# Order of VectorE's work in the last stage of a fused cross-attention kernel: first maxima, last sums, one wait

### What does this kernel compute?

```python
x = x + _attention(layer_norm(x), layer_norm(x), a1_*)      # 32 x 128 x 160
x = x + _attention(layer_norm(x), context, a2_*)            # context 32 x 128 x 256
x = _geglu_ff(layer_norm(x), w1, b1, w2, b2) + x

q = split_heads(x @ Wq.T)                                   # 20 heads of 8
out_text = softmax(q @ k.T / sqrt(8)) @ v                   # k, v from context[:, :77]
out_ip = softmax(q @ k_ip.T / sqrt(8)) @ v_ip               # k_ip, v_ip from context[:, 77:]
x = (merge(out_text) + merge(out_ip)) @ Wo.T + bo + x
```

### What was edited?

On VectorE, the maxima of round 0 are taken behind `hidden(1, 3)` and so ahead of the last gated tile, `hidden(1, 4)` (FT is 5). Round 0's shift goes ahead of the second half of the feed-forward's residual. The inversion of the last batch's sums goes ahead of the third batch's residual. On TensorE, the last batch's spread no longer waits for the third batch's residual (`x3_done`); its output product, which writes the bank that this residual reads, has that wait now.

```diff
             def spread_sums(b):
                 pe.wait_ge(r1_done, b + 1)
-                if b >= 1:
+                if 1 <= b < B - 1:
                     pe.wait_ge(x3_done, b)
-                else:
+                elif b == 0:
                     pe.wait_ge(qT1_done, len(QGROUPS))
...
             def y1_product(b):
                 if b < B - 1:
                     pe.wait_ge(o1_done, b + 1)
+                else:
+                    pe.wait_ge(x3_done, b)
...
                 if t == 1:
                     for b in range(2):
                         query_lows(b)
-            window_maxima(0)
+                if t == FT - 2:
+                    window_maxima(0)
+            shift(0)
             add_residual(2, [1])
-            shift(0)
             for r in range(1, ROUNDS + LAG1_V):
...
+            sums_inverted(B - 1)
             result(B - 2)
-            sums_inverted(B - 1)
             attended_last()
             result(B - 1)
```

### What did one profiled run look like?

The page is one execution under the profiler, slowest core; times in us unless marked ns, Lnnn a source line. Parts: engine busy times, 40 slices in busy tenths (PEclk is TensorE's granted clock), DMA queues, the critical chain, the costliest instruction groups (busy, mean ns, idle before and its releaser), DMA issues.

```text
span 237.7 us, 5411 instructions; the slowest of 8 cores (233.6 to 237.7 us)
## 1 busy us (share of the span) xinstructions
PE 225.7 (95%) x1990; PEld 191.5 (81%) x1990; DVE 138.2 (58%) x299; ACT 145.8 (61%) x485; POOL 133.2 (56%) x148
## 2 busy tenths in 40 slices
PE   5799999999999999999999999999999998899993
PEld 3477898889899988787888999887888895778882
DVE  1827776574656558356536374463672349988813
ACT  2348788794969523678838365482364456897750
POOL 0285599558798854026944806062735999913110
PEclk9999999999999999999999999999999999999999
DMA  5879958701916003000010000000000000000000
GB/s 109 177 166 249 242 153 223 249 5 31 250 33 180 3 0 124 3 1 0 6 40 3 0 3 0 3 1 0 20 0 1 3 0 0 3 0 17 3 19 28
DMA packets 11004, 13.94 MB, mean 59 GB/s; under 512 B 993, under 2 KB 7778, under 8 KB 10978
## 3 DMA queue, kind: packets, MB, share of 16 engines
q1 hardware_dynamic: 10832, 13.53, 21.6%
q10 hardware_dynamic: 146, 0.07, 0.1%
HBM read 13.27 MB, written 0.33 MB: 57 GB/s over the span
## 4 chain that ended last, share of the span: by engine, by line
PE 81%; DVE 6%; POOL 5%; ACT 3%; DMA 2%; issue 1%; SPq 0%; POOLq 0%; DVEq 0%; ACTq 0%
PE pAB L728 23%; PE pS L728 15%; PE pY L728 13%; PE pO L728 10%; PE pT_ L728 7%; PE pO L858 3%; PE pT_ L858 3%; DMA xc<-in_x 2%; PE pT_ L1111 2%; PE pY L1111 1%; POOL q_rest L372 1%; POOL prob L399 1%; POOL q_lo L372 1%; ACT prob L540 1%; DVE nmx L1280 1%
## 5 line engine op out<-in xcount | busy, mean ns | idle before, releaser
L399 POOL TENSOR_TENSOR prob<-prob,rden 128x512 f32<-128x512 f32 x40 | 41.0, 1040 | 50.7 <-DVE rden L1288 50.2
L540 ACT ACTIVATE prob<-pAB,nmx 128x128 f32<-128x128 f32 x80 | 28.2, 378 | 6.5 <-DVE nmx L1280 6.5
L540 ACT ACTIVATE prob<-pS,nmx 128x128 f32<-128x128 f32 x80 | 28.5, 425 | 0.0
L540 ACT ACTIVATION_READ_ACCUMULATOR prob<-pS,nmx 128x1 f32 x80 | 21.3, 266 | 0.0
L1280 DVE TENSOR_REDUCE nmx<-pAB 128x4 f32<-128x512 f32 x20 | 12.9, 686 | 9.6 <-PE pAB L728 9.6
L540 ACT ACTIVATION_READ_ACCUMULATOR prob<-pAB,nmx 128x1 f32 x80 | 17.3, 217 | 0.0
L1275 DVE COPY kT<-pAB 128x512 f32<-128x512 f32 x10 | 6.9, 692 | 15.5 <-PE pAB L728 15.5
L689 ACT ACTIVATE prob<-prob 128x1024 f32<-128x1024 f32 x10 | 10.6, 1061 | 6.7 <-DVE prob L1438 6.7
L531 ACT ACTIVATE pT<-pO 128x512 f32<-128x512 f32 x10 | 6.0, 604 | 13.6 <-PE pO L858 13.6
L1275 DVE COPY kT<-pS 128x512 f32<-128x512 f32 x9 | 6.2, 690 | 12.8 <-PE pS L728 12.6
L531 ACT ACTIVATE vz<-pO 128x512 f32<-128x512 f32 x10 | 6.0, 598 | 11.9 <-PE pO L858 11.9
(11 more groups left out here) (303 smaller groups left out, 690.1 us busy)
## 6 DMA issues: line engine op xcount, KB each, us to landing
staging<-in_k SPq DMA_DIRECT2D x5, 320.0 KB, 4.2
staging<-in_v SPq DMA_DIRECT2D x4, 320.0 KB, 3.6
staging<-in_q SPq DMA_DIRECT2D x3, 320.0 KB, 6.5
strA<-in_wo SPq DMA_DIRECT2D x1, 800.0 KB, 8.9
strB<-in_wo SPq DMA_DIRECT2D x1, 800.0 KB, 7.6
staging<-in_q_rest SPq DMA_DIRECT2D x3, 240.0 KB, 6.4
row<-in_rows SPq DMA_DIRECT2D x1, 640.0 KB, 10.0
staging<-in_w SPq DMA_DIRECT2D x2, 320.0 KB, 3.1
```

The source lines that it names most:

```text
L399: pool.tensor_tensor(v, v, rden[:, u % 2, hh, :].unsqueeze(2).broadcast_to([P, B, N]), ALU.mult).then_inc(norm_done, 1)
L540: last = nc.scalar.activation(prob[:, u % 2, hh, b * N:(b + 1) * N], duo[u % 2][hh][:, b * N:(b + 1) * N], ACT.Exp, bias=nmx[:, u % 2, hh, ...
```

### How long did it take before?

| | |
|---|---|
| time, median of 3 runs | 239.94 us (lowest 238.97) |
| the profiled execution: time, span | 239.51 us, 237.7 us |
| spans of the 8 cores | 233.6 to 237.7 us |
| granted TensorE clock | 1.00 of full speed (0.986 on one core) |
| busy share, PE / DVE / ACT / POOL | 95% / 58% / 61% / 56% |
| chain that ended last, PE / DVE / POOL / ACT | 81% / 6% / 5% / 3% |

### What happened to the run time?

The edit saved 1.0% of the run time.

| | before | after |
|---|---|---|
| time, median | 239.53 us (4 runs, lowest 238.97) | 236.72 us (4 runs, 236.44 to 237.48) |
| ratio of the times | | 0.9895, 95% interval 0.9856 to 0.9934 |
| the profiled execution: time, span | 239.51 us, 237.7 us | 236.65 us, 234.9 us |
| head: start of round 0's scores to the query transposes behind the query lows | 11.30 to 11.31 us on all 8 cores | 10.11 to 10.13 us |
| middle: from there to the start of the third batch's output product | 26.70 to 26.72 us | 26.70 to 26.72 us |

The kernel is about 1% faster. One of the before runs took 272.06 us in a disturbed state, and the ratio leaves it out.

What follows compares the result with a forecast made beforehand. VectorE's queue was to bound 195 to 204 us, TensorE the time from 204, and the last batch's serial steps the time after 231. Sum: 239.94 - 1.05 (head) - 1.25 (tail) = 237.6 us, range 236.4 to 239.0.

Steps and rivals of the forecast that it cites:

- VectorE paces the head: Last stage, 195 to 204 us: VectorE's queue was taken as the limit, so time saved there carries through; no separate size.
- The first maxima in the idle time: Head: round 0's maxima run while VectorE idles, second maxima start about 1.1 us earlier; counted 0.9 to 1.1 us saved.
- The late gated tile does not hold the product: Head: the last gated tile starts about 0.2 us late, unnoticed because TensorE uses it only at 195.49, behind query transposes.
- The tail, 1.25 us: Kernel's end: last inversion runs beside the third batch's projection, last spread starts at 231.95 instead of 233.21; 1.25 us saved.
- The way to the other side: Rival: maxima delay gated tile and residual, queries pace 196 to 204; head gains 0.3, stores absorb tail; 240.2 us, chance unstated.

### Why was the prediction right, and where it was off?

The kernel became 2.5 us faster (ratio 0.9895, interval 0.9856 to 0.9934), and the main cause is order alone. The instructions are the same (VectorE has 299 with 138.2 us of busy time before and after), and two stretches became shorter. The head, from the first scores of the last stage to the query transposes that follow VectorE's query lows, lost 1.20 us (11.31 to 10.11). The tail, from the third batch's output product to the last residual, lost 1.22 us (4.56 to 3.34). Between them 26.70 us are unchanged on every core. With the head's moves alone the kernel took 237.99 us and with the tail's alone 237.96, beside 239.27 before.

- **VectorE paces the head.** The prediction took VectorE's list for the limit from 195 to 204 us. That held up to round 1's shift, at 200.4: with one more maximum put ahead of round 1's, 0.71 us of VectorE's time, the head grew by 0.71 and the last stage's work behind it came 0.71 later. From there to 204 it did not hold. The chain that ended last goes through ScalarE, from round 1's exponential at 200.41 to its last query copy at 203.10, and VectorE idles 0.36 us ahead of its query lows. This cost the forecast nothing, as all of it hangs on the shift that came earlier.
- **The first maxima in the idle time, 1.1 us.** Round 0's maxima were to run in the time that VectorE idled ahead of the last gated tile, and with them all up to the second maxima, those of round 1, was to come earlier. The second maxima started 1.19 us earlier, the term was sized 0.9 to 1.1, and 1.05 went into the sum. The idle time ahead of the gated tile gave just that, 1.46 - 0.41 = 1.05. The rest, which the prediction did not see, is a wait of about 0.1 us of the residual for TensorE's last feed-forward product; with only the shift moved ahead of the residual, the head lost this part alone (0.15). The gated tile came only 0.14 late, not 0.2, and the residual not 0.1 later but at the same point to 0.02.
- **What the prediction left unsaid: the maxima alone win nothing.** It took the head's gain as one sum and never priced the two moves apart. With only the maxima ahead of the gated tile the head stayed at 11.31 us: VectorE then idled 1.09 us ahead of the residual, which waits for TensorE, with the ready shift behind it. With only the shift ahead of the residual it was 11.16. With both it was 10.11. The first move shifts the gap to the place ahead of the residual, the second fills it with the 1.2 us shift. The Trainium skill says of such a list (PSUM — Partial Sum Buffer, section "Engine vs sequencer instructions") that the queues of ScalarE, VectorE and GpSimd are strict FIFO. The trace agrees: with the maxima alone moved, the shift's inputs had stood since 194.8 and it started at 196.64, behind the residual of 196.23.
- **The late gated tile does not hold the product.** Right. TensorE used it 2.71 us behind the first scores (195.04 - 192.33), against 2.72 before (195.49 - 192.77), straight behind its query transposes.
- **The tail, 1.25 us.** Measured 1.22, and the mechanism is the predicted one. The inversion of the last sums runs beside the third batch's output product instead of behind it and the residual. The place of the inversion alone gave 0.80 and the moved wait 0.42: with the spread still waiting for the third batch's residual the stretch took 3.76 us instead of 3.34. The prediction put both into one number. The spread over the heads came 1.28 us earlier, counted from the third batch's product (2.43 to 1.15), and not all of it arrived: the last product, which has the moved wait now, started 0.15 behind the first multiplication instead of 0.05.
- **The way to the other side,** in which the maxima hold the gated tile and the residual, and the queries pace 196 to 204 us, fell: the residual came no later with the whole change, and with the shift alone moved, when the residual and with it the input transposes came 1.06 us later, the head still became 0.15 shorter. The stores took nothing back: the span ends 2.4 us behind the last residual's start, before and after.
- **The predicted time, 237.6, was 0.9 over the measured 236.72.** Most of that is the start of the sum and not its differences. The sum started from 239.94, and eight later runs of the same kernel had a median of 239.27 and none above 239.55: 0.67 us of the 0.9. The differences, 2.30 predicted and 2.42 measured, give another 0.12. From 239.27, with the measured 2.42, the sum gives 236.85.

### What carries over to other kernels?

When an engine with an ordered list idles ahead of an item, look also at the next item that waits: filling the first gap pays only if the work behind the next wait can go ahead of it too, so price the moves together and on the same landmark (here 0.00 and 0.15 us alone, 1.20 together). At the end of a kernel, put the operation that starts the longest remaining chain ahead of one that only feeds a store, and let each wait stand before the instruction that truly needs it (0.80 and 0.42 us here). A list can look full and still wait: compare the distance of two starts with that of the same pair elsewhere (1.31 against 1.20 us here). Measure such moves between two landmarks of one core: they agreed to 0.02 us over eight cores, while the whole times of one kernel scattered by 0.6 to 1.0 and the start of the stage by 4 us from core to core.

### What did the runs show of the hardware?

Handing over from VectorE to TensorE did not cost the same each time. The spread started 0.05 us behind the inversion's end, by the timeline of before (232.21 + 0.95 to 233.21), and 0.14 behind the residual's end in the run that kept the old wait (230.90 + 0.33 to 231.37). TensorE's weight loads of that run, with the idle time ahead of them:

```profile
231.34 0.30 PEld L728 LDWEIGHTS pAB<-V,spread 128*128 128x128 f32 x2 [0.79 <-DVE V L1449]
```

The profile names the inversion as releaser though it had ended at 230.81. The load started 0.11 behind the residual, which is the other wait ahead of it. The last output product shows the same difference. Before it has one wait, and starts 0.05 behind the first multiplication:

```profile
233.81 0.29 DVE L1455 TENSOR_TENSOR V<-V,pAB 128x128 f32<-128x128 f32 x1 [0.65 <-ACT V L699]
234.15 1.08 PE L728 MATMUL pY<-staging,V 128*128 128x160 f32 x6
```

After, it has the moved wait ahead of its own, already met at 230.65 by the third batch's residual, and starts 0.15 behind the multiplication:

```profile
230.88 0.29 DVE L1457 TENSOR_TENSOR V<-V,pAB 128x128 f32<-128x128 f32 x1 [0.23 <-ACT V L699]
231.32 1.05 PE L728 MATMUL pY<-staging,V 128*128 128x160 f32 x6
```

In these traces the slow hand-overs, 0.14 to 0.15, are those in which the wait met last is the second of two, and the quick ones, 0.05, those in which it is the only one or the first. That this is the cause is not shown: the two waits were not exchanged.

VectorE's operations cost less of its list than their own length. The maximum of 0.79 us was followed after 0.71, the residual of 0.48 after 0.40, the pair of 1.28 after 1.19. The Trainium skill (VectorE: DVE Perf Modes, section "Two Vector instructions with no wait between them") has a held instruction start only once every earlier one has finished; the others may start before that, and these, by the trace, did. For a sum over a full list the distance of the starts is the number to use.
